# Expert outputs scattered by DMA to a table by token and rank, and the shared expert moved into the router's time

## The chip, the cores and the metric

The kernel runs on one core of one Trainium2 chip. The metric is the device time of one execution in microseconds (us), as the median of several. Lower is better. In this kernel the engines are used so: TensorE (PE) for matrix products and transposes, VectorE (DVE) and ScalarE (ACT) for element-wise work and for carrying products out of PSUM, GpSimd (POOL) for small element-wise work and for indirect DMAs, and SyncE (SP) for all other DMAs.

## What is computed

The reference is a two-layer decoder on 1024 tokens of width 256. Only the last sublayer, a mixture of experts, is touched by the change. Cut to what matters:

```python
logits = xf @ w_router.T                       # 1024 x 64
top_vals, top_idx = jax.lax.top_k(logits, 4)
w_tok = softmax(top_vals)
# per expert: its first 32 tokens in order of token number (C = 32)
x_ec = xf[tok_ec]                              # 64 x 32 x 256
g = silu(x_ec @ w_gate); u = x_ec @ w_up       # 256 -> 192
y = (g * u) @ w_down                           # 192 -> 256
combined = zeros.at[tok_ec].add(y * w_ec)      # each token: the sum of up to 4 experts
combined += (silu(xf @ w_sh_gate) * (xf @ w_sh_up)) @ w_sh_down   # the shared expert, all tokens
```

Everything is float32. The four weight sums of one token come from four different experts, so a token's rank (0 to 3, its position in the top four) names one of its contributions uniquely.

## The kernel before

The whole decoder is one program. Each engine has its own list of instructions, written out by hand, and semaphores (`S(name)`) order them; nothing is scheduled by a compiler. Tokens lie in 8 tiles of 128 (`NT`), and the 64 experts are taken in 16 groups of four (`NG`); a group has 4 x 32 = 128 rows, one for each place of its experts. The weights of two experts are one transfer of 1.18 MB into a slot, so a group uses two slots and 2.36 MB. There are 10 slots (`SLOTS`); 8 are filled early in the program, 2 when the normed rows have been written (L377), and each pair is filled again when the group that used it has been multiplied (L381 to L386, which wait for `F_yP`).

The last stage goes like this:

- The normed rows go to a DRAM table `h_dram` (L376). PE makes the logits, DVE takes the top eight and their positions (L1721, L1724), makes one-hot masks of the top four (L1731 to L1734) and the softmax weights `f_wG` (L1738 to L1741), which SP writes beside the rows (L380). PE counts tokens for each expert (L940, 36 products), DVE compares the counts with the places (`compare`, L1772), PE adds the comparisons (`places`, L947), and DVE makes token numbers of them (`tokens`, L1779 to L1782). A gather on POOL (L482) fetches the 128 rows of a group, each with its 64 weights.
- The order of PE's work is the loop over `units` (L1039): 8 units of the shared expert, one for each tile of tokens, and then the 16 groups. A shared unit is an up product into bank 0 or 1 (L931), Silu on ACT (L1286), a product with the other half on DVE (`hidden`, L1744), a turn (L957), and a down product into the accumulators of the stream in banks 4 to 7 (L970). A group has the turn of its gathered rows (`x_turn`, L978), its up product (L988), its turn of the hidden rows, and its down product (L1000) into bank 3. Up products run one unit ahead. The first shared units' up products run early; everything else of the shared expert starts after the first `places`.
- ACT carries each group's result out, times its weights (`y_rows`, L1275). DVE splits it into three bf16 parts (`parts`, L1816 to L1819) and makes a one-hot matrix of 128 x 1024 from the token numbers (L1806). PE multiplies the two (`to_tokens`, L1019): 8 tiles x 3 parts = 24 products for each group, all added up in banks 4 to 7. In its iteration a group's `to_tokens` is that of two groups before.
- Weights come late in some groups: the places of groups 4 to 15 are found inside the loop, at groups 1, 3 and 5 (`PLACES_AT`, four groups each time).
- At the end DVE adds the four banks to the stream (L1840) and SP writes the result (L389).

Of the kernel before, what the change touches and what calls it, by code (L numbers as in the profile page):

```python
# [21 lines left out]
NT = 8  # L22
# [50 lines left out]
def program(nc, x, ctx_in, w256, w64, wup, wfc, bcol, brow, cst, factors, experts, shdown, out):  # L73
    with ExitStack() as ctx:
# [155 lines left out]
        xg = take(4 * (D + NE), shape="p (b d) -> p b d", b=4)  # L230
# [4 lines left out]
        yg = take(2 * D, shape="p (b d) -> p b d", b=2)  # L235
        yr = take(2 * D, shape="p (b d) -> p b d", b=2)
        y3 = take(2 * 3 * D, BF16, "p (b r d) -> p b r d", b=2, r=3)
        f_to = take(4 * TOK, BF16, "p (b n) -> p b n", b=4)
        f_num = take(TOK)
        f_wG = take(NT * NE, shape="p (t e) -> p t e", t=NT)  # L240
# [5 lines left out]
        f_pw = take(8, shape="p (b n) -> p b n", b=2)  # L246
        f_last = place[0]
        f_oh = take(NT * 4 * NE, BF16, "p (t k e) -> p t k e", t=NT, k=4)
        f_oh2 = take(NT * 2 * NE, BF16, "p (t k e) -> p t k e", t=NT, k=2)
        QE = NE // 4  # L250
        f_cmp = take(2 * NT * QE * CAP, BF16, "p (b t e c) -> p b t e c", b=2, t=NT, c=CAP)
        f_end = place[0]
        in_arena = [ar[:, ARENA - (i + 1) * PAIR:ARENA - i * PAIR] for i in range((ARENA - f_last) // PAIR)]
# [13 lines left out]
        pw = sb("pw", [P, NG])  # L267
# [6 lines left out]
        h_dram = nc.dram_tensor("h_dram", (TOK, D + NE), F32, kind="Internal").ap()  # L274
# [8 lines left out]
        PLACES_AT = (1, 3, 5)  # L283
# [13 lines left out]
        ROUND = 3  # L297
        block = ctx.enter_context(nc.Block())
# [36 lines left out]
        def _(sp):  # L335
# [21 lines left out]
            sp.dma_start(W[:, :, n:W_ALL], w256[:, :, n:W_ALL]).then_inc(S("wB_in"), 16)  # L357
            sp.dma_start(shd[:], shdown).then_inc(S("shd_in"), 16)
# [21 lines left out]
            sp.dma_start(h_rows[:, :, D:D + NE], f_wG).then_inc(S("h_out"), 16)  # L380
            for g in range(NG):  # L381

                for i in range(SLOTS + 2 * g, min(SLOTS + 2 * g + 2, NE // 2)):
                    if i % 2 == 0:
                        sp.wait_ge(S("F_yP"), g + 1)
                    sp.dma_start(slots[i % SLOTS], experts[i]).then_inc(S(f"slot{i % SLOTS // 2}"), 16)  # L386
            for t in range(NT):
                sp.wait_ge(S("F_x"), t // 2 + 1)
                sp.dma_start(out[t], xs[:, t, :]).then_inc(S("out"), 16)  # L389
            sp.wait_ge(S("out"), 16 * NT)  # L390

        @block.gpsimd
        def _(pool):
            pool.memset(eps[:, 0:1], 1e-5).then_inc(S("eps"), 1)
            pool.memset(eps[:, 1:2], 1e-6).then_inc(S("eps"), 1)
            pool.memset(eps[:, 2:3], MAGIC8).then_inc(S("eps"), 1)

            pool.wait_ge(S("cst_in"), 16)
            pool.tensor_scalar(a_tb, cs[:, C_COLS["kc"][0]:C_COLS["kc"][0] + 2 * P], A_SCALE, None,
                               ALU.mult).then_inc(S("A_v0"), 1)  # L400

            pool.wait_ge(S("ctxT"), 4)
            pool.memset(heads(a_v, AH, AC)[:, :, :, AC:AC + 1], 1.0).then_inc(S("A_v0"), 1)

            pool.wait_ge(S("A_v0"), 2)
            pool.memset(a_v[:, :, AH * (AC + 1):], 0.0).then_inc(S("A_v0"), 1)
# [15 lines left out]
            pool.memset(heads(b_v, BH, BD)[:, :, :, BD:BD + 1], 1.0).then_inc(S("B_v0"), 1)  # L422
            pool.wait_ge(S("B_v0"), 1)
            pool.memset(b_v[:, :, BH * (BD + 1):], 0.0).then_inc(S("B_v0"), 1)
# [7 lines left out]
            pool.memset(e_k4[:, :, :, 3, :], 0.0).then_inc(S("E_0"), 1)  # L432
# [23 lines left out]
            pool.memset(e_q4.rearrange("p b t h r d -> p (b t h) r d")[:, :, 3, :], 0.0).then_inc(S("E_0"), 1)  # L456
# [6 lines left out]
            for n in range(NT * EH):  # L463
# [8 lines left out]
            pool.wait_ge(S("F_num"), 1)  # L472
            pool.iota(f_num, [[1, TOK]], base=0, channel_multiplier=0,
                      allow_small_or_imprecise_dtypes=True).then_inc(S("F_num"), 1)

            pool.wait_ge(S("h_out"), 32)
            for g in range(NG):
# [4 lines left out]
                pool.indirect_dma_start(xg[:, g % 4, :], None, h_dram,  # L482
                                        bass.IndirectOffsetOnAxis(ap=toki[:, g:g + 1], axis=0)
                                        ).then_inc(S(f"F_xg{g % 4}"), 16)


        @block.tensor
        def _(pe):
# [121 lines left out]
            pe.wait_ge(S("A_v0"), 3)  # L610
# [77 lines left out]
            pe.wait_ge(S("B_v0"), 2)  # L688
# [124 lines left out]
            pe.wait_ge(S("E_0"), 2)  # L813
# [122 lines left out]
            for t in range(2):  # L936
                shared_up(t, t)
            pe.wait_ge(S("F_mask"), 1)
            pe.wait_ge(S("F_cb"), 2)
            for a in range(NT):  # L940
                for b in range(a + 1):
                    i = mm(bank(3)[:, 64 * a:64 * a + 64], f_oneb if b < a else f_utb, f_mask[:, b, :],
                           b == 0, b == a)
            i.then_inc(S("F_lgP"), 1)
            pe.wait_ge(S("shd_in"), 16)

            def places(q, groups=range(4)):  # L947

                pe.wait_ge(S("F_cmp"), 1 if groups.stop == 1 else 2 * (q + 1) + 1)
                for g in groups:  # L950
                    for t in range(NT):
                        i = mm(bank(3)[:, 2 * (4 * q + g):2 * (4 * q + g) + 1],
                               f_cmp[:, q % 2, t, 4 * g:4 * g + 4, :].rearrange("p e c -> p (e c)"), f_oneb[:, 0:1],
                               t == 0, t == NT - 1)
                i.then_inc(S("F_tokP"), 1)

# [13 lines left out]
            def shared_down(n, t):  # L970
# [5 lines left out]
                   skip_group_check=True).then_inc(S("F_shP"), 1)  # L976

# [22 lines left out]
            def experts_down(n, g):  # L1000
                if g >= 1:
                    pe.wait_ge(S("F_y"), g)
                pe.wait_ge(S("F_toki"), 2 + sum(g >= at for at in PLACES_AT))
# [15 lines left out]
            def to_tokens(g):  # L1019

                pe.wait_ge(S("F_y3"), g + 1)
                pe.wait_ge(S("F_to"), g + 1)
                for t in range(NT):
                    for r in range(3):
                        i = mm(to_stream(t), f_to[:, g % 4, tok(t)], y3[:, g % 2, r, :],
                               False, g == NG - 1 and r == 2, skip_group_check=True)
                    if g == NG - 1 and t % 2:
                        i.then_inc(S("F_allP"), 1)
                if g < NG - 1:
                    i.then_inc(S("F_toP"), 1)  # L1030

            def up(n):
                if n >= 2:
                    pe.wait_ge(S("F_hh"), n - 1)
                (experts_up if units[n][0] == "experts" else shared_up)(n, units[n][1])

            pe.wait_ge(S("F_df"), 1)
            places(0, range(1))
            for n, (kind, g) in enumerate(units):  # L1039
                for g1 in gathered_at(n):  # L1040
                    x_turn(g1, n)
                if 0 < n < len(units) - 1:
# [4 lines left out]
                if 1 <= n <= NT:  # L1047
                    shared_down(n - 1, n - 1)
                if n == 3:
                    places(0, range(1, 4))  # L1050
                if kind == "experts":
                    if g in PLACES_AT:
                        pe.wait_ge(S("F_y"), g)
                        places(PLACES_AT.index(g) + 1)
                    if g >= 2:
                        to_tokens(g - 2)
                    pe.wait_ge(S("F_hT"), n + 1)
                    experts_down(n, g)
            for g in (NG - 2, NG - 1):
                to_tokens(g)  # L1060
# [3 lines left out]
        def _(act):  # L1064
# [196 lines left out]
            act.wait_ge(S("F_df"), 1)  # L1261
            act.activation(f_wG, f_wG, ACT.Exp).then_inc(S("F_ex"), 1)

# [6 lines left out]
            def y_rows(g):  # L1270
                act.wait_ge(S("F_yP"), g + 1)
                act.wait_ge(S("F_pw"), g + 1)
                if g >= 2:
                    act.wait_ge(S("F_y3"), g - 1)
                copy(yg[:, g % 2, :], bank(3)[:, (g % 2) * D:(g % 2) * D + D], "F_y", pw[:, g:g + 1])  # L1275
# [6 lines left out]
            for n, (kind, g) in enumerate(units):  # L1282
# [3 lines left out]
                act.activation(sg[:, n % 2, :], bank(n % 2)[:, 0:HID], ACT.Silu).then_inc(S("F_silu"), 1)  # L1286
                if 1 <= n <= NT:
                    shared_T(n - 1)
                if n > NT:
                    y_rows(g - 1)  # L1290
                for g1 in gathered_at(n):
                    x_T(g1)
            y_rows(NG - 1)
# [3 lines left out]
        def _(dve):  # L1297
# [72 lines left out]
            dve.wait_ge(S("A_v0"), 3)  # L1370
# [346 lines left out]
            dve.memset(f_oneb, 1.0).then_inc(S("F_cb"), 1)  # L1717
            dve.wait_ge(S("F_lgP"), 1)
# [10 lines left out]

            with nc.allow_low_precision("zeros and ones"):  # L1730
# [3 lines left out]
                dve.tensor_tensor(f_mask, f_oh2[:, :, 0, :], f_oh2[:, :, 1, :], ALU.add).then_inc(S("F_mask"), 1)  # L1734

            dve.wait_ge(S("F_ex"), 1)
            dve.wait_ge(S("F_mask"), 1)
            link(dve.tensor_tensor(f_wG, f_wG, f_mask, ALU.mult))  # L1738
            link(dve.tensor_reduce(wsm[:, 0, :], f_wG, AX.X, ALU.add))
            link(dve.reciprocal(wsm[:, 1, :], wsm[:, 0, :]))  # L1740
# [3 lines left out]
            def hidden(n):  # L1744

                dve.wait_ge(S("F_silu"), n + 1)
                if n >= 2:
                    dve.wait_ge(S("F_hTP"), n - 1)
                b = bank(n % 2)
                i = dve.tensor_tensor(hg[:, n % 2, 0:HID], sg[:, n % 2, :], b[:, HID:2 * HID], ALU.mult)  # L1750
# [179 lines left out]
```

## Time and profile before

| what | value |
|---|---|
| median of 3 runs | 691.26 us (690.36 to 691.62) |
| the profiled execution, its own time | 691.34 us |
| its span, first to last instruction | 689.5 us |
| PE, DVE, ACT, POOL busy | 557.2, 492.4, 385.8, 133.2 us |
| DMA | 67.52 MB moved |
| mean granted TensorE clock | 0.944 |

The span is one profiled execution, 1.84 us shorter than that execution's own time. Times in the trace count from the start of the span. The last stage (from the logits on) fills some 145 us of it. Busy shares are averages over stages that have different limits, so the stage is read by itself: by windows, by the timeline of each engine, and by the chain of work that ended last. The granted clock is a share of 2.4 GHz: 1.00 is 2.4 GHz, 0.50 is 1.2 GHz.

### The profile page before, as it was taken

How to read it: one execution, taken by the hardware profiler on the slowest of the kernel's cores; microseconds unless marked ns; L12 is line 12 of the kernel's file. 1: busy time of each engine (PE TensorE's matmuls, PEld its weight loads, DVE VectorE, ACT ScalarE, POOL GpSimd, SP SyncE). 2: the span in 40 equal slices, each digit the busy share in tenths (PEclk: the TensorE clock that was granted, in tenths of full speed). 3: DMA queues.
4: the chain of work that ended last, by engine and by line, in shares of the span. 5: the costliest groups of instructions: out<-in, count | busy, mean ns of one | idle time of the engine just before them, and what ended most of it. 6: DMA issues, size and time to landing. Idle time of an engine off the chain costs nothing.

```text
span 689.5 us, 14714 instructions
## 1 busy us (share of the span) xinstructions
PE 557.2 (81%) x5717; PEld 350.4 (51%) x5717; DVE 492.4 (71%) x979; ACT 385.8 (56%) x731; POOL 133.2 (19%) x212
## 2 busy tenths in 40 slices
PE   3977889979799598965787776777777589699997
PEld 3334557646677464664444333333336454365555
DVE  4283553476588878679799999999993754584554
ACT  2135555825766464366799999999993312111110
POOL 1051223015200580030111111111110011241100
PEclk9998999999899899989699999999998879899999
DMA  6700000030000000000762545555551511799931
GB/s 219 252 1 1 1 1 1 2 122 1 1 3 5 1 0 1 0 1 1 300 250 32 93 93 91 95 93 95 92 96 28 199 27 29 303 348 395 416 165 62
DMA packets 71043, 67.52 MB, mean 98 GB/s; under 512 B 60992, under 2 KB 65600, under 8 KB 66496
## 3 DMA queue, kind: packets, MB, share of 16 engines
q1 hardware_dynamic: 70208, 63.97, 30.3%
q0 software_dynamic: 768, 2.62, 1.2%
q8 instruction: 46, 0.75, 0.5%
q14 instruction: 21, 0.17, 0.1%
HBM read 50.58 MB, written 2.36 MB: 77 GB/s over the span
## 4 chain that ended last, share of the span: by engine, by line
PE 52%; DVE 18%; issue 12%; ACT 9%; DMA 5%; POOL 4%; SPq 0%; ACTq 0%; DVEq 0%; POOLq 0%
PE ps L490 40%; ACT ar L1248 4%; DMA ar<-ar 3%; DVE ar L1675 3%; PE ps L498 3%; PE ps L872 2%; PE ps L585 2%; ACT ar L329 2%; ACT ar L1066 2%; DVE ar L331 2%; POOL ar L411 1%; DMA ar<-in_ctx 1%; DVE ar L1396 1%; PE ps L723 1%; PE ps L985 1%
## 5 line engine op out<-in xcount | busy, mean ns | idle before, releaser
L490 PE MATMUL ps<-ar 128*128 128x16 f16 (+11 forms) x3932 | 330.3, 288 | 74.8 <-ACT ar L329 30.3
L490 PEld LDWEIGHTS ps<-ar 128*128 128x128 f16 (+4 forms) x3932 | 183.7, 127 | 194.3 <-issue 92.6
L1675 DVE TENSOR_REDUCE ar<-ps 128x1 f32<-128x1024 f32 x128 | 154.6, 1222 | 5.1 <-PE ps L490 3.8
L1248 ACT ACTIVATE ar<-ps,ar 128x1024 uint16<-128x1024 f32 x128 | 153.7, 1202 | 7.0 <-POOL ar L466 3.0
L1066 ACT ACTIVATE ar<-ps 128x512 f32<-128x512 f32 (+3 forms) x88 | 49.9, 604 | 37.7 <-PE ps L916 9.7
L466 POOL TENSOR_SCALAR ar<-ar 128x1 f32<-128x1 f32 x128 | 33.9, 265 | 173.5 <-DVE ar L1675 173.5
L1112 ACT ACTIVATE ar<-ps,ar 128x128 f32<-128x128 f32 x128 | 34.7, 383 | 41.1 <-DVE ar L1422 41.1
L872 PE MATMUL ps<-idb,ar 128*128 128x128 bf16 x608 | 55.7, 221 | 1.5 <-ACT ar L1248 1.5
L1422 DVE TENSOR_REDUCE ar<-ps 128x8 f32<-128x1024 f32 x16 | 19.6, 1225 | 41.9 <-PE ps L490 41.9
L482 POOL DMA_INDIRECT ar<-h_dram,toki x16 | 23.6, 1474 | 92.9 <-DVE pw L1803 60.8
L1066 ACT ACTIVATE ar<-ps,pw 128x256 f32<-128x256 f32 x16 | 7.6, 473 | 60.6 <-PE ps L490 60.6
L1177 ACT ACTIVATE ar<-ps 128x1024 f32<-128x1024 f32 x32 | 31.0, 1021 | 14.1 <-PE ps L490 14.1
L872 PEld LDWEIGHTS ps<-idb,ar 128*128 128x128 bf16 x608 | 36.0, 98 | 3.9 <-ACT ar L1248 3.0
L490 PE MATMUL ps<-hT,W 128*128 128x512 f32 (+1 forms) x80 | 35.4, 598 | 0.0
L1757 DVE COPY ar<-ps 128x256 f32<-128x256 f32 x16 | 6.8, 425 | 37.6 <-PE ps L964 37.6
L411 POOL TENSOR_TENSOR ar<-ar 128x512 f32<-128x512 f32 x16 | 20.3, 1269 | 67.1 <-DVE ar L1396 66.9
L331 DVE COPY ar<-ps 128x256 uint32<-128x256 uint32 x76 | 31.1, 409 | 2.1 <-PE ps L872 2.1
L490 PE MATMUL ps<-W,hT 128*128 128x256 f32 (+2 forms) x128 | 32.1, 401 | 0.1
L329 ACT ACTIVATE ar<-ps 128x256 uint32<-128x256 uint32 x76 | 28.4, 374 | 0.7 <-PE ps L872 0.7
L498 PE MATMUL ps<-cs,hrow 128*128 128x128 f32 x96 | 18.7, 375 | 11.4 <-DVE hrow L1327 8.5
L1286 ACT ACTIVATE ar<-ps 128x192 f32<-128x192 f32 x24 | 7.8, 330 | 33.6 <-PE ps L490 33.6
L490 PEld LDWEIGHTS ps<-W,hT 128*128 128x128 f32 x128 | 21.9, 200 | 6.4 <-issue 2.9
(193 smaller groups left out, 772.1 us busy)
## 6 DMA issues: line engine op xcount, KB each, us to landing
ar<-in_experts SPq DMA_DIRECT2D x23, 1152.0 KB, 8.8
W<-in_experts SPq DMA_DIRECT2D x6, 1152.0 KB, 10.2
ctx_place<-in_experts SPq DMA_DIRECT2D x3, 1152.0 KB, 11.2
W<-in_w SPq DMA_DIRECT2D x1, 3264.0 KB, 12.9
ar<-in_factors SPq DMA_DIRECT2D x1, 2048.0 KB, 8.0
ar<-ar SPq DMA_TRANSPOSE x104, 2.5
xs<-in_x SPq DMA_DIRECT2D x1, 1024.0 KB, 5.6
ar<-in_ctx SPq DMA_DIRECT2D x1, 1024.0 KB, 8.5
```

The costliest lines, as they stand in the source:

```text
L329: eng.activation(o, i, ACT.Copy).then_inc(S("E_uTs"), 1)
L331: eng.tensor_copy(o, i).then_inc(S("E_uT"), 1)
L411: pool.tensor_tensor(a_q[:, p % 8, 512 * (p // 8):512 * (p // 8) + 512], a_rt[:, p % 2, 0, :], a_rt[:, p % 2, 1, :], ALU.add).then_inc(S(" ...
L466: pool.tensor_scalar(e_bi[:, n:n + 1], e_nm[:, n:n + 1], e_sq[:, t, h:h + 1], LN255, ALU.mult, ALU.add).then_inc(S("E_bi"), 1)
L490: return pe.matmul(o, l, r, start=start, stop=stop, **kw)
L498: i = pe.transpose(bank(first + 2 * c + k)[:, tok(t % 4)], src[:, t, k * P:(k + 1) * P], ident)
L872: i = pe.transpose(bank(b).bitcast(BF16)[:, tok(k - ks[0])], e_u[:, n % NU, tok(k)].bitcast(BF16), idb[:])
L1066: return act.activation(o, i, ACT.Copy, scale=scale).then_inc(S(n), 1)
L1112: i = act.activation(a_p[:, b % 2, h, :], bank(4 + g)[:, tok(j)], ACT.Exp, bias=a_nm[:, b, h:h + 1])
L1177: act.activation(b_e[:, n % 4, :, :], bank(2 * (n % 3), 2).rearrange("p (h n) -> p h n", h=8), ACT.Exp, scale=BD ** -0.5).then_inc(S("B_e" ...
L1248: act.activation(e_u[:, n % NU, :], bank(2 * (n % 3), 2), ACT.Exp, bias=e_bi[:, n:n + 1], scale=e_sq[:, t, h:h + 1], accum_out=e_sum[:, n: ...
L1675: dve.tensor_reduce(e_nm[:, n:n + 1], bank(2 * (n % 3), 2), AX.X, ALU.max, negate=True).then_inc(S("E_nm"), 1)
```

## The change

1. A table `y_dram` in DRAM has one row of 256 floats for each token and rank (4096), and 128 more rows for places without a token. It is zeroed early in the program by one DMA of 4 MB. Each group's result, times its weights, is scattered to it by an indirect DMA on POOL; the row number is 4 x token + rank. At the end eight DMAs read the table back, four ranks of a token side by side (512 KB for each tile of tokens); DVE adds two ranks to the other two, PE adds the last two by a product with the identity, and DVE adds that to the stream. The one-hot matrices, the bf16 parts and `to_tokens` are gone. A scatter waits for the scatter before it. The ranks lie beside the weights in `h_dram`, so rows gathered are 384 floats and not 320.
2. The shared expert's units start as soon as the logits' differences are made, between the steps of the router, and no longer after the first `places`. `compare` and `places` of groups 4 to 7 run before the first group, those of 8 to 11 at group 1, those of 12 to 15 at group 3. The Exp of the router comes after the first two Silus.
3. A group's down product moves behind the next group's up product and turn. With the arena space that comes free there are 12 slots, 4 of them filled at L377.

The diff, cut to its core:

```diff
-        PLACES_AT = (1, 3, 5)
+        PLACES_AT = (1, 3)
@@ SP
+            sp.wait_ge(S("eps"), 4)
+            sp.dma_start(y_dram[0:4 * TOK, :].rearrange("(p r) d -> p r d", p=P),
+                         shd[:, 0, :].unsqueeze(1).to_broadcast([P, 4 * TOK // P, D])).then_inc(S("out"), 16)
+            sp.wait_ge(S("out"), 16)
             sp.dma_start(shd[:], shdown).then_inc(S("shd_in"), 16)
...
-            sp.dma_start(h_rows[:, :, D:D + NE], f_wG).then_inc(S("h_out"), 16)
+            sp.dma_start(h_rows[:, :, D:D + 2 * NE], f_wr).then_inc(S("h_out"), 16)
...
+            for b in range(4):
+                sp.wait_ge(S(f"F_ys{b}"), 16 * NG // 4)
+            for t in range(NT):
+                sp.dma_start(f_in[:, t, :], y_dram[4 * P * t:4 * P * (t + 1), :].rearrange("(p r) d -> p (r d)", r=4)
+                             ).then_inc(S(summands(t)[0]), 16)
@@ POOL
+            def scatter(g):
+                pool.wait_ge(S("F_y"), g + 1)
+                pool.wait_ge(S("F_pw"), g + 1)
+                if g:
+                    pool.wait_ge(S(f"F_ys{(g - 1) % 4}"), 16 * ((g - 1) // 4 + 1))
+                pool.indirect_dma_start(y_dram, bass.IndirectOffsetOnAxis(ap=f_dest[:, g:g + 1], axis=0),
+                                        yg[:, g % 4, :], None).then_inc(S(f"F_ys{g % 4}"), 16)
+            for g in range(NG + 6):
+                if g < NG:
+                    gather(g)
+                if g >= 6:
+                    scatter(g - 6)
@@ PE
+            def shared(n):
+                turn_hidden(n)
+                if n + 2 < NT:
+                    pe.wait_ge(S("F_hh"), n + 1)
+                    shared_up(n + 2, n + 2)
+                if n >= 1:
+                    shared_down(n - 1, n - 1)
...
+            pe.wait_ge(S("F_df"), 1)
+            shared(0)
+            pe.wait_ge(S("F_cb"), 3)
             for a in range(NT):
                 for b in range(a + 1):
                     i = mm(bank(3)[:, 64 * a:64 * a + 64], f_oneb if b < a else f_utb, f_mask[:, b, :],
...
-            def to_tokens(g):
-                for t in range(NT):
-                    for r in range(3):
-                        i = mm(to_stream(t), f_to[:, g % 4, tok(t)], y3[:, g % 2, r, :],
+            def add_ranks(t):
+                pe.wait_ge(S("F_to"), t + 1)
+                pe.wait_ge(S("F_x"), 1 + t // 2)
+                for r in range(2):
+                    i = mm(to_stream(t), ident, f_in[:, t, r * D:(r + 1) * D], t % 2 == 0 and r == 0,
...
+            shared(1)
             places(0, range(1))
+            for n in range(2, NT):
+                if n == NT - 1:
+                    x_turn(0, n)
+                    up(NT)
+                    pe.wait_ge(S("F_xgT"), 1)
+                shared(n)
+                if n == 3:
+                    places(0, range(1, 4))
+                if n == 5:
+                    places(1)
+            for g in range(NG):
+                n = NT + g
                 for g1 in gathered_at(n):
                     x_turn(g1, n)
+                if g + 1 < NG:
                     up(n + 1)
                 turn_hidden(n)
+                if g in PLACES_AT:
+                    places(PLACES_AT.index(g) + 2)
+                if g == 0:
+                    shared_down(NT - 1, NT - 1)
+                else:
+                    experts_down(n - 1, g - 1)
+            experts_down(NT + NG - 1, NG - 1)
+            for t in range(NT):
+                add_ranks(t)
@@ DVE, router
+            hidden(0)
             (one-hot masks, L1731 to L1734)
+            hidden(1)
             (f_wG times mask, its sum)
+                link(dve.tensor_tensor(f_oh3, f_oh[:, :, 2, :], f_oh[:, :, 3, :], ALU.add))
+            link(dve.scalar_tensor_tensor(f_rank, f_oh3, 2.0, f_oh2[:, :, 1, :], ALU.mult, ALU.add))
@@ DVE, for each group
-                dve.tensor_scalar(f_to[:, g % 4, :], f_num, tokr[:, g:g + 1], None,
-                                  ALU.is_equal).then_inc(S("F_to"), 1)
+                link(dve.scalar_tensor_tensor(f_to[:, 0, g:g + 1], tokr[:, g:g + 1], 4.0, f_pr[:, g, 1:2], ALU.mult,
+                                              ALU.add))
+                dve.tensor_copy(f_dest[:, g:g + 1], f_to[:, 0, g:g + 1]).then_inc(S("F_pw"), 1)
-            def parts(g):
@@ DVE, end
+            for t in range(NT):
+                dve.wait_ge(S(summands(t)[0]), summands(t)[1])
+                dve.tensor_tensor(f_in[:, t, 0:2 * D], f_in[:, t, 0:2 * D], f_in[:, t, 2 * D:4 * D],
+                                  ALU.add).then_inc(S("F_to"), 1)
+                if t % 2 and t > 1:
+                    stream(t // 2 - 1)
+            stream(NT // 2 - 1)
```

Not printed above: DVE carries out the shared expert's sums of two tiles at each of groups 4 to 7; ACT's `y_rows` of a group comes after the Silu two groups later.

## Rows read from the trace of the kernel before

**Rows 1.** The page: the span.

```profile
span 689.5 us, 14714 instructions
```

**Rows 2.** Windows: PE, PEld, DVE, ACT, POOL busy, granted clock, DMA share, GB/s.

```profile
546.00:550.00 4.00, 1.09 (x4) 0.34 (x2) 3.93 (x16) 1.85 (x2) 0.00 (x0) 1.00 0.89 368
550.00:556.00 6.00, 2.10 (x36) 1.95 (x36) 5.69 (x10) 0.61 (x3) 0.00 (x0) 0.62 0.15 37
556.00:562.00 6.00, 5.80 (x21) 3.29 (x22) 4.67 (x9) 1.10 (x3) 2.11 (x1) 0.53 0.16 41
...
630.00:660.00 30.00, 30.00 (x308) 17.25 (x300) 15.27 (x50) 5.38 (x15) 3.76 (x4) 1.00 1.01 417
660.00:664.00 4.00, 4.00 (x46) 2.83 (x42) 3.05 (x10) 0.33 (x1) 0.00 (x0) 1.00 0.47 193
```

**Rows 3.** Chain of work that ended last (start, us, what), from the logits on.

```profile
556.20 0.36 PE ps L490 x8
...
590.93 4.86 DMA ar<-h_dram,toki
...
630.86 3.76 PE ps L490 x40
```

**Rows 4.** Groups of instructions by line and form, 540 to 690 us: busy us, mean ns.

```profile
L490 PE MATMUL ps<-ar 128*128 128x256 bf16 x384 | 44.4, 273 | 0.0
...
L1772 DVE TENSOR_TENSOR ar<-ar 128x2048 bf16<-128x2048 bf16 x6 | 13.7, 2286 | 0.0
```

**Rows 5.** Timeline of SP: start, us, what it issued.

```profile
585.17 18.59 SPq L386 DMA_DIRECT2D ar<-in_experts  x5
...
646.51 6.72 SPq L386 DMA_DIRECT2D ar<-in_experts  x4
683.94 3.79 SPq L389 DMA_DIRECT2D out<-xs  x8
```

**Rows 6.** Two other windows, columns as in rows 2.

```profile
334.00:354.00 20.00, 15.98 (x192) 9.91 (x192) 18.78 (x27) 19.15 (x38) 3.18 (x12) 0.86 1.01 424
...
540.00:544.00 4.00, 4.00 (x33) 4.00 (x32) 0.96 (x3) 1.88 (x2) 0.00 (x0) 0.85 0.95 278
```

**Rows 7.** Timeline of PE in the shared expert and the first groups.

```profile
551.76 2.10 PE L490 MATMUL ps<-ar 128*128 128x64 bf16 x36 [4.67 <-DVE ar L1734]
...
559.86 2.06 PE L490 MATMUL ps<-shd,ar 128*128 128x256 f32 x4
561.85 1.56 PE L490 MATMUL ps<-W,hT 128*128 128x384 f32 x4
...
564.62 1.56 PE L490 MATMUL ps<-W,hT 128*128 128x384 f32 x4
...
580.09 0.44 PE L985 MATMUL ps<-cs,ar 128*128 128x128 f32 x2
581.05 1.50 PE L490 MATMUL ps<-ar 128*32 128x384 f32 x16 [0.52 <-issue]
...
583.90 1.21 PE L490 MATMUL ps<-ar 128*32 128x256 f32 x16
```

**Rows 8.** Timeline of DVE: in the router, and at the end.

```profile
551.81 0.69 DVE L1738 TENSOR_TENSOR ar<-ar 128x512 f32<-128x512 f32 x1
...
555.96 0.35 DVE L1750 TENSOR_TENSOR ar<-ar,ps 128x192 f32<-128x192 f32 x1
...
683.23 2.65 DVE L1840 TENSOR_TENSOR xs<-xs,ps 128x512 f32<-128x512 f32 x4 [1.31 <-PE ps L490]
```

**Rows 9.** The gathers (L482): ns of POOL (min/median/max), and issue to landing.

```profile
L482 POOL DMA_INDIRECT ar<-h_dram,toki x16: 940/944/2897, 558.0 to 651.6; - x16
...
DMA to landing us min/median/max: 2.9/6.1/9.4
```

**Rows 10.** DMA issues: KB of one, median us to landing.

```profile
out<-xs SPq DMA_DIRECT2D x8, 128.0 KB, 1.8
```

**Rows 11.** Two windows where PE is busy half of the time, columns as in rows 2.

```profile
516.00:520.00 4.00, 1.85 (x37) 1.30 (x36) 2.11 (x5) 3.35 (x8) 0.53 (x2) 1.00 0.51 102
520.00:524.00 4.00, 2.12 (x28) 1.58 (x28) 0.29 (x1) 0.51 (x2) 0.00 (x0) 0.59 0.21 43
```

More of the change, by code:

```diff
@@ L297, in program, with summands @@
         ROUND = 3
+        def summands(t):
+            if t < SLOTS // 2:
+                return f"slot{t}", 16 * sum(i % SLOTS // 2 == t for i in range(NE // 2)) + 16
+            return (("h_out", 48), ("x_in", 32))[t - SLOTS // 2]
         block = ctx.enter_context(nc.Block())
@@ L976, in shared_down, with places @@
                    skip_group_check=True).then_inc(S("F_shP"), 1)
+            def shared(n):
[5 more added lines that the diff above has]
+                    shared_down(n - 1, n - 1)
+            pe.wait_ge(S("shd_in"), 16)
+            for t in range(2):
+                shared_up(t, t)
+            pe.wait_ge(S("F_df"), 1)
+            shared(0)
+            pe.wait_ge(S("F_cb"), 3)
+            pe.wait_ge(S("F_cb"), 2)
+            for a in range(NT):
+                for b in range(a + 1):
+                    i = mm(bank(3)[:, 64 * a:64 * a + 64], f_oneb if b < a else f_utb, f_mask[:, b, :],
+                           b == 0, b == a)
+            i.then_inc(S("F_lgP"), 1)
+            def places(q, groups=range(4)):
+                pe.wait_ge(S("F_cmp"), 1 if groups.stop == 1 else 2 * (q + 1) + 1)
+                for g in groups:
+                    for t in range(NT):
+                        i = mm(bank(3)[:, 2 * (4 * q + g):2 * (4 * q + g) + 1],
+                               f_cmp[:, q % 2, t, 4 * g:4 * g + 4, :].rearrange("p e c -> p (e c)"), f_oneb[:, 0:1],
+                               t == 0, t == NT - 1)
+                i.then_inc(S("F_tokP"), 1)
             def x_turn(g, turned):
@@ L1002, in experts_down @@
                     pe.wait_ge(S("F_y"), g)
-                pe.wait_ge(S("F_toki"), 2 + sum(g >= at for at in PLACES_AT))
+                pe.wait_ge(S("F_toki"), 3 + sum(g + 1 >= at for at in PLACES_AT))
                 b = n % 2
@@ L1046, in _ @@
                 turn_hidden(n)
[L1047 to L1060, printed above, removed]
+                if g in PLACES_AT:
+                    pe.wait_ge(S("F_y"), g - 1)
+                    places(PLACES_AT.index(g) + 2)
[3 more added lines that the diff above has]
+                    experts_down(n - 1, g - 1)
+            pe.wait_ge(S("F_hT"), NT + NG)
+            experts_down(NT + NG - 1, NG - 1)
+            for t in range(NT):
+                add_ranks(t)
         @block.scalar
@@ L1717, in _, with hidden @@
             dve.memset(f_oneb, 1.0).then_inc(S("F_cb"), 1)
+            def hidden(n):
+                dve.wait_ge(S("F_silu"), n + 1)
+                if n >= 2:
+                    dve.wait_ge(S("F_hTP"), n - 1)
+                b = bank(n % 2)
+                i = dve.tensor_tensor(hg[:, n % 2, 0:HID], sg[:, n % 2, :], b[:, HID:2 * HID], ALU.mult)
+                if units[n][0] == "experts":
+                    i = dve.tensor_tensor(hg[:, n % 2, HID:D], sg[:, n % 2, P:HID], b[:, HID + P:2 * HID], ALU.mult)
+                i.then_inc(S("F_hh"), 1)
             dve.wait_ge(S("F_lgP"), 1)
@@ L1742, in _ @@
                               ALU.mult).then_inc(S("F_wG"), 1)
[L1744 to L1750, printed above, removed]
-                if units[n][0] == "experts":
-                    i = dve.tensor_tensor(hg[:, n % 2, HID:D], sg[:, n % 2, P:HID], b[:, HID + P:2 * HID], ALU.mult)
-                i.then_inc(S("F_hh"), 1)
             def hidden_T(n):
@@ L1785, in _ @@
             compare(0, range(NT), range(4))
-            hidden(0)
+            hidden(2)
             tokens(0, range(1))
-            hidden(1)
             compare(0, half[0], range(4, QE))
-            hidden(2)
+            hidden(3)
             compare(0, half[1], range(4, QE))
-            hidden(3)
+            hidden(4)
             tokens(0, range(1, 4))
-            for n in range(4, NT):
-                hidden(n)
-            dve.wait_ge(S("F_num"), 2)
+            compare(1, half[0])
@@ L1798, in place_weights @@
+            hidden(5)
+            compare(1, half[1])
+            hidden(6)
+            tokens(1)
+            hidden(7)
+            compare(2, half[0])
+            compare(2, half[1])
             def place_weights(g):
                 dve.wait_ge(S(f"F_xg{g % 4}"), 16 * (g // 4 + 1))
-                link(dve.tensor_tensor(f_pw[:, g % 2, :], xg[:, g % 4, D + 4 * g:D + 4 * g + 4], const("pm"), ALU.mult))
-                dve.tensor_reduce(pw[:, g:g + 1], f_pw[:, g % 2, :], AX.X, ALU.add).then_inc(S("F_pw"), 1)
@@ L1822, in _ @@
             place_weights(0)
-            compare(1, half[0])
             for g in range(NG):
@@ L1827, in _ @@
                 hidden_T(n)
-                if g:
-                    parts(g - 1)
                 if g in PLACES_AT:
-                    tokens(PLACES_AT.index(g) + 1)
+                    tokens(PLACES_AT.index(g) + 2)
                 if g + 1 < NG:
                     place_weights(g + 1)
-                if g < 5:
-                    compare((g + 3) // 2, half[(g + 1) % 2])
-            parts(NG - 1)
-            for b in range(NT // 2):
-                dve.wait_ge(S("F_allP"), b + 1)
-                v = xs[:, 2 * b:2 * b + 2, :].rearrange("p t d -> p (t d)")
-                dve.tensor_tensor(v, v, bank(4 + b), ALU.add).then_inc(S("F_x"), 1)
+                if g in (1, 2):
+                    compare(3, half[g - 1])
+                if 4 <= g < 8:
+                    b = g - 4
+                    dve.wait_ge(S("F_shP"), 2 * b + 2)
+                    v = xs[:, 2 * b:2 * b + 2, :].rearrange("p t d -> p (t d)")
+                    dve.tensor_tensor(v, v, bank(4 + b), ALU.add).then_inc(S("F_x"), 1)
+            for t in range(NT):
+                dve.wait_ge(S(summands(t)[0]), summands(t)[1])
[4 more added lines that the diff above has]
+            stream(NT // 2 - 1)
 def _tables():
```

140 lines of the change are left out of this document (59 added, 81 removed).

## The prediction

> **What bounds the kernel now.** The stages before the logits are untouched but for a DMA of zeros, so I read the last 145 us of the span of 689.5 us [rows 1]. I read the windows first, then the chain of waits, then the groups by form, and last SP's timeline, because the bytes still to be moved are what a faster PE runs into.
>
> The windows show four stretches [rows 2]. From 546 to 556 us PE is busy 3.2 of 10 us, waiting for DVE's router steps, and its granted clock falls to 1.2 GHz until about 562. Then come the shared units at full clock. Then PE stands still once, from 590.9 to 595.8, for a gather [rows 3]. From 596 on PE is never idle. In the chain of waits a group takes 5.92 us (the pieces of 3.76 us follow each other at that distance [rows 3]); the reader should see that nearly all of them are PE. Of a group's 5.92 us, 24 bf16 products are `to_tokens`: 384 of them [rows 4] at 2.61 us for a group's 24, by the distance between one group's first and its down product.
>
> That looks like PE as the only limit, and it isn't. In the window 630 to 660 the DMA share is 1.01 at 417 GB/s [rows 2]. A window in which only weights are loaded, with nothing short of data, shows 1.01 and 424 GB/s [rows 6], so 417 to 424 is what the queues give and not what PE asks for. A group's 2.36 MB of weights and 0.164 MB of gathered rows take 2.52 / 0.418 = 6.0 us, a little more than PE's 5.92. Refills start with the first group's down product at 585.2 [rows 5], and the last lands at 660 + 0.47 x 4 = 661.9 [rows 2]. The end, some 28 us later, belongs to PE, which has three to four groups to work off.
>
> So two limits lie on top of each other: 5.92 us of PE and 6.0 us of DMA for each group. The change takes only the first away.
>
> **The change part by part.** I follow the new path in time: when the first refill goes out, how long the refills take, and what comes after the last.
>
> *Front, to the first down product (585.1 before).* DVE's chain to the first `places` gets two `hidden` of 0.35 us and two rank steps of at most 0.69 [rows 8]: 1.8 to 2.1 us more, so the first `places` runs at 558.1 and not at 556.2 [rows 3]. PE does two turns, two ups and one down of the shared expert before it. After it come five more shared units at 2.77 us (561.85 to 564.62 [rows 7]) less one up of 1.5; the other `places` of the first eight groups, 0.6 + 0.9; 1.5 us in which PE waits for `hidden` behind `compare`s of 2.29 us [rows 4]; the gathered turn with the first group's up, 2.5 (0.96 from 580.09 to 581.05, then 1.5 [rows 7]); the last shared unit, 1.4. That is 577.4. Iteration 0 is the same work as from 580.09 to 583.90, 3.8 us. Iteration 1, which now comes before the first down product, has two gathered turns (1.4), an up (1.4), a turn (0.3), four groups' `places` (0.9), `tokens` on DVE, for which bank 3 has to wait (0.7), and the down product, 1.2 [rows 7]. Sum: 558.1 + 12.4 + 1.5 + 1.5 + 2.5 + 1.4 + 3.8 + 5.9 = 587.1. The clock could still fall around 551; I put 0.4 us on it (1.7 us lost, one in four). First refill 587.5, 2.4 later than before: the half-clock time that goes is given back by the `places` and the group that now lie ahead. The bound from below is 586, with no DVE wait; from above 590, with the fall of the clock and a longer `compare`.
>
> The stall of 4.9 us [rows 3] goes, since those places are found earlier; what is late next is a slot of weights. The gathers of 384 floats are covered by the two iterations between a gather and its turn.
>
> *The refills.* With 12 slots, 20 transfers are left and not 22: 23.6 MB. Nine gathers of 0.197 MB and about 12 scatters of 0.131 MB share the queues: 3.4 MB. The sum of 27.0 MB at 418 GB/s is 64.6 us. The scatters write 1 KB rows to DRAM; the nearest row is the window in which the normed rows go out in 1 KB pieces, 278 GB/s [rows 6]. By it 12 scatters cost 5.7 us and not 3.8. I take 66.5 us; the ends are 64 (424 GB/s, writes free) and 69 (the rate of the first 30 us of refills before, 392 GB/s). PE needs only 5.92 - 2.61 = 3.3 us for a group plus waits, so it has used up its six resident groups 16 us in and waits for weights from then on, at 6.6 us a group. DMA always has three groups in its queue. With the first 1 us to start: last weights at 587.5 + 1 + 66.5 = 655.0.
>
> *After the last weights.* Up product 1.4, turn 0.3, then three down products (13, 14, 15) of 1.2 with turns and ACT's copies between: 6.6 us; 1 us more for a low clock in part of it. The down product of group 13 is at +3.0, its rows at +3.6. Its scatter, and then 14 and 15, run one behind the other, each waiting for the landing of the one before. No scatter is in the trace. The nearest rows are the gathers, 2.9 us from issue to landing when nothing else runs and 6.1 in the median [rows 9], and writes of the same 128 KB by SP, 1.8 us [rows 10]. I take 3.2 plus 0.3 of waking. From +4.1: 3 x 3.5 is +14.5 with rounding, 669.5. Bounds: 3 x 2.1, and 3 x 6.4.
>
> The Trainium skill (DMA: Bandwidth & Descriptors, Anatomy of one DMA) fits a software-generated transfer as about 2.0 us plus bytes over 436 GB/s, 2.3 us for 128 KB, and says that waiting for the target memory's receipt is most of it, heaviest where that is HBM. By its figure the chain of three would end 2.7 us sooner; the trace's own gathers of 160 KB, at 2.9 and not 2.4, speak for more than the fit.
>
> Reading back: 4.19 MB at 424 GB/s is 9.9 us, and 1.8 before the first bytes arrive: last tile at 681.2, first at 672.7. DVE adds a tile in 0.69 [rows 8], faster than they come (1.25). PE has stood for 10 us and starts at the low clock, where two products of 256 columns took 2.0 us (559.86 to 561.85) against 1.15 at the full one [rows 7]. It got its clock back after some 5 us of work there. So 2.2 tiles in the first 4.5 us, from 673.5, and the other 5.8 at 1.15: 684.7, 2.7 us later than with a full clock all along. Then DVE 0.8 [rows 8] and the last two writes, 0.9 of issue and 1.8 to land, 0.3 to the end of the span: 688.5.
>
> *What is hidden.* The zeros: 4 MB behind the weights of the first layers at about 21 us; at 278 GB/s they take 15 us, and SP has nothing more to issue before 124 us. If that cover went, 15 us at most. The two more slots land at about 555, before the weights of the router are written. The stream's first four additions on DVE (2.8 us) lie in groups where PE waits.
>
> *The sum.* 587.5 + 67.5 + 14.5 + 11.7 + 3.5 (PE's lag) + 3.8 (DVE and writes) = 688.5. Before, it was 689.5, so PE's 16 x 2.61 = 42 us turn into 1.0 us. Most goes because DMA keeps 6 us a group; of what was left (the last down product ends at 662.6 and not at about 679) the scatters' chain and the table's reading take 16 back. With 1.84 us outside the span: **690.3 us**.
>
> **The rivals.**
>
> *PE was the real limit and sets the pace again.* 3.3 us a group: the weights would have to come at 760 GB/s. The rows that show a share of 1.01 at 424 exclude it [rows 6]. It would give 690.3 less 20, about 670 us; chance 0.03.
>
> *Cheap scatters and a full clock: faster.* Refills in 64 us, a scatter at 2.3, and PE at the full clock through the end: -2.5 - 3.6 - 2.0, about 682 to 686 us. For it: small writes by SP land in 1.8 [rows 10]. Against it: PE was busy 1.85 of 4 us, and then the clock fell [rows 11], which is about the load that it gets while it waits for weights. By the skill's fit above it would be 687.6 from that term alone. Chance 0.20.
>
> *The chain of scatters is the new bound: slower.* Under full queues gathers took 6.1 us to land, up to 9.4 [rows 9], and a group comes each 6.6 us. A scatter may start only when the one before has landed. Above 6.3 us of landing the chain falls behind, by 1 to 2.5 us for each group; at the last weights two or three more scatters are queued, each 3.5 us. POOL holds the next gather in the same order, so PE gets late too. That gives 697 to 700 us. For it: it is a write to DRAM, and the queue of weights is deeper than before. Against it: once the queues were steadily full, gathers took 6.1. Chance 0.27.
>
> **How the numbers follow.** A measurement of this kernel can tell about 0.2% (1.4 us) from no change: 689.9 to 692.6 is the same. The main case has 0.50 and its own range is 687 to 694; its centre is nearly at an edge, so it gives 0.17 to faster, 0.20 to the same and 0.13 to slower. The two fast rivals give 0.23 to faster, the slow one 0.27 to slower. Faster 0.40, same 0.20, slower 0.40. The range, 682 to 699, takes in both middle rivals and leaves out the first and the tails. Cases of both signs are likely; 690.3 is that of the likeliest.
>
> **What would show it.** In the new profile: a first refill at 587 to 588; a DMA share of 1.0 without a gap over 65 us and up products that wait for slots from about the sixth group on; the last weights near 655; three scatters in a row after the last down product, 3.5 us apart; 4 MB read in 12 us; PE's first two tiles at the low clock. The forecast is wrong if scatters slow the weights by more than their bytes, if the chain of scatters is behind at the last weights, or if PE doesn't wait for weights at all.

## The result, and the profile after

| | median, us | ratio to the kernel before | 95% interval |
|---|---|---|---|
| before | 691.22 | | |
| changed | 696.12 | 1.0083 | 1.0065 to 1.0102 |

The change makes the kernel slower by 0.8%, some 5.7 us. The forecast was 690.3, a hair faster, with 682 to 699 as its range: the time lies in the range, on the side of the rival in which the chain of scatters is the new bound (697 to 700).

The profiled execution took 699.82 us, with a span of 697.8; it is 3.7 us above the median. Most of that lies ahead of the change: SP writes the normed rows at 542.50, and at 539.38 before. Part of it goes with PE's granted clock, 0.79 on average from 104 to 120 us and 0.89 before: at 120 us the trace is 1.5 us behind. In the seven kernels below the clock was 1.00 there. So times of this trace are compared from the first refill on. The zeros cost nothing: up to 102 us POOL's instructions stand at the same times to 0.2 us in both traces, and the five variants below that write the same zeros reach the normed rows at 538.3 to 539.9.

SP's timeline after (start, us, what it issued); it answers to [rows 5]:

```profile
590.46 10.42 SPq L402 DMA_DIRECT2D ar<-in_experts  x5
...
645.07 0.43 SPq L402 DMA_DIRECT2D ctx_place<-in_experts  x1
679.98 4.04 SPq L406 DMA_DIRECT2D ar<-y_dram  x8
688.84 7.11 SPq L410 DMA_DIRECT2D out<-xs  x8
```

The windows after (PE, PEld, DVE, ACT, POOL busy, granted clock, DMA share, GB/s); they answer to [rows 2]:

```profile
600.00:650.00 50.00, 34.76 (x296) 10.42 (x288) 13.46 (x60) 8.65 (x24) 13.75 (x14) 0.81 1.01 420
650.00:655.00 5.00, 2.30 (x18) 0.70 (x18) 0.00 (x0) 0.75 (x2) 1.96 (x2) 0.85 1.01 415
655.00:660.00 5.00, 5.00 (x46) 1.62 (x46) 1.49 (x8) 1.41 (x4) 0.99 (x1) 0.81 0.25 94
...
665.00:680.00 15.00, 2.15 (x32) 0.49 (x24) 0.27 (x1) 0.95 (x2) 4.60 (x5) 0.69 0.12 44
680.00:685.00 5.00, 0.47 (x1) 0.47 (x2) 0.69 (x1) 0.00 (x0) 0.00 (x0) 0.50 0.83 281
```

The reader should see four things. The first refill is at 590.46 and the queues are full (1.01, 420 GB/s) until about 656; the last transfer of weights, issued at 645.07, lands 12.1 us later, at 657.2. PE is busy 35 of 50 us there, where it was busy all the time before. Then come 15 us, 665 to 680, in which PE (2.15 us busy) and DMA (a share of 0.12) have hardly any work. And the end, from 680 to 697.8, is the table's reading and adding.

POOL's timeline says what fills the 15 us. Of the 16 scatters (L509), these are the ones around the last weights:

```profile
644.40 0.99 POOL L509 DMA_INDIRECT y_dram<-ar,f_dest  x1 [4.58 <-DMA y_dram<-ar,f_dest]
645.69 0.97 POOL L500 DMA_INDIRECT ar<-h_dram,toki  x1 [0.30 <-issue]
651.56 0.99 POOL L509 DMA_INDIRECT y_dram<-ar,f_dest  x1 [4.90 <-DMA y_dram<-ar,f_dest]
652.86 0.97 POOL L500 DMA_INDIRECT ar<-h_dram,toki  x1 [0.30 <-issue]
658.12 0.99 POOL L509 DMA_INDIRECT y_dram<-ar,f_dest  x1 [4.29 <-DMA y_dram<-ar,f_dest]
661.56 0.98 POOL L509 DMA_INDIRECT y_dram<-ar,f_dest  x1 [2.46 <-ACT ar L1115]
664.75 0.97 POOL L509 DMA_INDIRECT y_dram<-ar,f_dest  x1 [2.20 <-ACT ar L1115]
667.94 0.97 POOL L509 DMA_INDIRECT y_dram<-ar,f_dest  x1 [2.22 <-DMA y_dram<-ar,f_dest]
671.12 0.97 POOL L509 DMA_INDIRECT y_dram<-ar,f_dest  x1 [2.21 <-DMA y_dram<-ar,f_dest]
674.31 0.97 POOL L509 DMA_INDIRECT y_dram<-ar,f_dest  x1 [2.21 <-DMA y_dram<-ar,f_dest]
677.49 0.97 POOL L509 DMA_INDIRECT y_dram<-ar,f_dest  x1 [2.21 <-DMA y_dram<-ar,f_dest]
```

Seven scatters start after the last weights, the first two 3.4 us apart and the others 3.19. Before that they are 7.3 us apart: nine from 593.10 to 651.56. Two lines name ACT as what released the scatter (661.56 and 664.75), but both scatters start 0.8 us after the landing of the one before, as the others do. The times to landing of those nine, and of the seven that follow:

```profile
DMA to landing us min/median/max: 5.8/6.4/7.6
...
DMA to landing us min/median/max: 2.4/2.4/2.6
```

In the chain of work that ended last, the step from one to the next is landing, then some 0.8 us of POOL's own queue (0.04 + 0.53 + 0.04 + 0.17; below "waking"):

```profile
615.77 6.74 DMA y_dram<-ar,f_dest
622.53 0.04 POOLq L508
622.57 0.53 issue
623.10 0.04 POOLq L499
623.14 0.17 issue
623.31 6.29 DMA y_dram<-ar,f_dest
```

PE's waits in the groups (586 to 665 us; us in total, times, longest) are for gathered rows (L1029 is the turn of them), which stand behind a waiting scatter on POOL, and none is for weights:

```profile
PE ps L1029 <- DMA ar<-h_dram,toki: 17.9, 7, 5.0
PE ps L523 <- DVE toki L1837: 1.4, 2, 0.8
```

### The profile page after: what moved, and what is told of

It reads as the page before. It is cut to its first block, busy times and chain, and to the rows that moved or that the text cites. A ratio compares the mean times of both kernels' runs of the same rounds, so it can differ in the third digit from the quotient of the medians.

```text
span 697.8 us, 14000 instructions
## 1 busy us (share of the span) xinstructions
PE 536.2 (77%) x5365; PEld 322.0 (46%) x5365; DVE 474.2 (68%) x945; ACT 388.1 (56%) x732; POOL 146.7 (21%) x228
## 4 chain that ended last, share of the span: by engine, by line
PE 40%; DVE 17%; DMA 14%; issue 14%; ACT 9%; POOL 4%; SPq 1%; POOLq 0%; ACTq 0%; DVEq 0%
PE ps L523 30%; DMA y_dram<-ar,f_dest 8%; ACT ar L1297 4%; DVE ar L1725 3%; PE ps L531 3%; DMA ar<-ar 2%; PE ps L905 2%; PE ps L618 2%; ACT ar L341 2%; ACT ar L1115 2%; DVE ar L343 1%; POOL ar L433 1%; DMA ar<-y_dram 1%; DMA ar<-in_ctx 1%; DVE ar L1446 1%
## 5 line engine op out<-in xcount | busy, mean ns | idle before, releaser
L523 PE MATMUL ps<-ar 128*128 128x16 f16 (+12 forms) x3548 | 295.6, 299 | 69.5 <-ACT ar L341 29.8
L523 PEld LDWEIGHTS ps<-ar 128*32 128x32 f32 (+6 forms) x3548 | 147.0, 131 | 190.0 <-issue 93.2
L1161 ACT ACTIVATE ar<-ps,ar 128x128 f32<-128x128 f32 x128 | 34.8, 383 | 42.3 <-DVE ar L1472 42.3
L500 POOL DMA_INDIRECT ar<-h_dram,toki x16 | 21.8, 1364 | 46.0 <-DMA h_dram<-ar 24.5
L509 POOL DMA_INDIRECT y_dram<-ar,f_dest x16 | 15.8, 985 | 56.7 <-DMA y_dram<-ar,f_dest 51.8
L531 PE MATMUL ps<-cs,hrow 128*128 128x128 f32 x96 | 18.5, 372 | 11.4 <-DVE hrow L1377 8.5
L523 PE MATMUL ps<-W,ar 128*32 128x384 f32 (+3 forms) x128 | 25.9, 468 | 0.6 <-issue 0.6
L618 PE MATMUL ps<-cs,ar 128*128 128x128 f32 x128 | 18.8, 295 | 8.7 <-issue 7.0
## 6 DMA issues: line engine op xcount, KB each, us to landing
ar<-in_experts SPq DMA_DIRECT2D x23, 1152.0 KB, 12.1
y_dram<-shd SPq DMA_DIRECT2D x1, 4096.0 KB, 22.8
W<-in_w SPq DMA_DIRECT2D x1, 3264.0 KB, 12.1
```

The lines of the kernel that those rows point to most:

```text
L523: return pe.matmul(o, l, r, start=start, stop=stop, **kw)
L531: i = pe.transpose(bank(first + 2 * c + k)[:, tok(t % 4)], src[:, t, k * P:(k + 1) * P], ident)
L618: i = pe.transpose(bank(g % 2)[:, tok(j)], a_p[:, b % 2, 4 * g + j, :], ident)
L1161: i = act.activation(a_p[:, b % 2, h, :], bank(4 + g)[:, tok(j)], ACT.Exp, bias=a_nm[:, b, h:h + 1])
```

## The experiments

The theory: the chain of scatters costs what was lost. A scatter may start when the one before has landed, 6.4 + 0.8 us under full queues, against some 6.6 us in which the weights of a group come. The rivals: the writes slow the weights by more than their bytes, or the front gained less than it should.

**Two tables, and four.** The scatters go to tables in turn, and each waits for the one before in its own table.

```diff
-                if g:
-                    pool.wait_ge(S(f"F_ys{(g - 1) % 4}"), 16 * ((g - 1) // 4 + 1))
-                pool.indirect_dma_start(y_dram, ...
+                if g >= 2:
+                    pool.wait_ge(S(f"F_ys{(g - 2) % 4}"), 16 * ((g - 2) // 4 + 1))
+                pool.indirect_dma_start(y_drams[g % 2], ...
```

> The changed kernel with two tables: even groups scatter to the one, odd groups to the other, and a scatter waits for the one two before, not the one before. Only the first table is read back, so the contributions of the odd groups are left out of the result; the bytes scattered and read are those of the changed kernel. Theory (the chain of scatters bounds the end: each lands 6.4 us after its issue under the full queue of weights and starts 0.8 us after the one before has landed, 7.3 us a group against 6.6 for the weights, so seven are left when the last weights land): with two in flight the chain keeps up, only groups 13 to 15 are left after the last weights, the table is complete some 11 us after them and not 23.7, and the time falls by about 12.5 us from 696.1 to 683 to 685. Rival (the scatters' writes slow the weights, or the front is late): nothing changes, 695 to 697.

> As with two tables, but four, and a scatter waits for the one four before; only the first table is read back, so three quarters of the experts' contributions are left out. Theory: the chain is no limit any more with two, so four give the same time within 1 us, 682.5 to 685. If the order of POOL's queue (gathers behind a waiting scatter) were what costs, four would be faster than two by several us.

Measured: 687.35 us with two (ratio to before 0.9950, 0.9929 to 0.9970), 686.37 with four (0.9916, 0.9885 to 0.9946). The chain is the cause: with it lifted 9 us come back, and the rival, 695 to 697, falls. The second step adds 1 us by the medians and 2.3 by the ratios; the intervals overlap. The gain is smaller than the 12.5 expected, and both times lie above their expected ranges. With two tables PE waits for weights and hardly for gathers (586 to 665 us):

```profile
PE ps L524 <- DMA ar<-in_experts: 7.5, 3, 3.1
PE ps L524 <- DMA ctx_place<-in_experts: 5.1, 2, 3.0
PE ps L524 <- DMA W<-in_experts: 3.2, 2, 2.1
...
PE ps L1030 <- DMA ar<-h_dram,toki: 0.8, 1, 0.8
```

Its last scatters and the reading, POOL's and SP's timelines:

```profile
660.34 0.97 POOL L510 DMA_INDIRECT y_dram<-ar,f_dest  x1 [5.03 <-ACT ar L1116]
662.35 0.97 POOL L510 DMA_INDIRECT y_dram<-ar,f_dest  x1 [1.04 <-ACT ar L1116]
664.20 0.97 POOL L510 DMA_INDIRECT y_dram<-ar,f_dest  x1 [0.88 <-ACT ar L1116]
```

```profile
588.08 10.64 SPq L403 DMA_DIRECT2D ar<-in_experts  x5
...
666.68 4.16 SPq L407 DMA_DIRECT2D ar<-y_dram  x8
```

From first refill to reading: 78.6 us, and 89.5 with the chain, 10.9 less. Part of the difference to 12.5 is that the chain had also kept scatters out of the time of the weights, nine and not thirteen: its last weights landed 66.7 us after the first refill, here 68.3 (637.72 + 18.7 = 656.4).

**One scatter.**

```diff
-                if g >= 6:
+                if g - 6 == NG - 1:
                     scatter(g - 6)
```

SP reads the table when this scatter has landed, and ACT's `y_rows` wait for no scatter.

> The changed kernel with the scatter of the last group alone; the contributions of groups 0 to 14 never reach the table and are left out. Theory: the chain is gone, and 1.6 to 2 MB of writes less lie beside the weights, so the last weights land 3 to 5 us sooner than with the chain alone lifted: 678 to 681. Rival (the writes slow the weights by much more than their bytes): below 675. Rival (the scatters cost nothing, the time went elsewhere): 693 or more.

Measured: 682.61 us (0.9871, 0.9831 to 0.9910), 3.8 us below four tables and above the 678 to 681 expected. With four tables thirteen scatters start before the last weights land: 1.70 MB, 4.1 us at 418 GB/s. The writes don't slow the weights measurably beyond their bytes: with all scatters the queues moved 419 GB/s from 598 to 650 us (two tables and four alike), and with none among the weights 419 from 598 to 648. The rival below 675 falls.

**The front alone.** The kernel before with the changed order of the front. On PE, for one:

```diff
+            pe.wait_ge(S("F_df"), 1)
+            shared(0)
             (36 counting products)
-            for n, (kind, g) in enumerate(units):
+            shared(1)
+            places(0, range(1))
+            for n in range(2, NT):
+                ...
+                shared(n)
+                if n == 5:
+                    places(1)
```

> The kernel before with the second part of the change alone: the shared expert's units between the router's steps, the places of groups 4 to 7 before the first group, those of 8 to 11 and 12 to 15 at groups 1 and 3. One-hot products, 10 slots and the place of the down product stay. Theory: PE gets to its uninterrupted stretch about 7 us earlier (no stall of 4.9 us for a gather, 2.5 us of half clock gone), weights arrive just in time at 6.0 us a group against PE's 5.9, and the time falls to 683 to 686. Then the scatters alone cost 10 to 13 us. Rival (the weights are the limit behind it): the gain of the front is lost again to waits for slots, 689 to 691.

Measured: 682.62 us (0.9872, 0.9836 to 0.9908). The theory holds, and this is the fastest kernel with a whole result: 1.3% faster than the kernel before, 2.1% faster than the changed one. So the change is a front that gains 8 to 9 us, and a rest that costs some 14: the scatters with the table, and the third part (the later down product, the two slots more). SP's timeline:

```profile
581.99 14.75 SPq L386 DMA_DIRECT2D ar<-in_experts  x5
...
676.09 3.78 SPq L389 DMA_DIRECT2D out<-xs  x8
```

The first refill comes 3.2 us before that of the kernel before [rows 5], the outputs 7.9 us before.

No run separates the third part of the change. The traces show both sides of it: from the writing of the normed rows to the first refill it is 43.2 us here (538.82 to 581.99) and 48.0 in the changed kernel (542.50 to 590.46). What differs up to there is mainly the later down product and the steps for the ranks. In return two transfers of weights fewer are left, 2.36 MB or 5.6 us at 418 GB/s. And even with a single scatter (682.61) the changed kernel is no faster than the front alone, though its PE has no one-hot products to do.

**The earlier places alone.** The kernel before with `places(1)` in its sixth shared unit and the later ones at groups 1 and 3.

> The kernel before with the earlier places alone (those of groups 4 to 7 before the first group, 8 to 11 at group 1, 12 to 15 at group 3); the shared expert stays behind the first places. The front alone took 8 us off (690.6 to 682.6). If the gather's stall of 4.9 us is the larger part of that, this gives 4 to 5 us: 685.5 to 687, and the shared expert's earlier start the rest. Rival (the idle and the half clock between the router's steps were the cost): 689 to 690.5.

Measured: 687.84 us against 692.27 of the kernel before in the same session (0.9953, 0.9916 to 0.9989). That is 3.2 us by the ratio (0.8 to 5.8) and 4.4 by the medians, of the 8.8 that the ratio of the front alone gives; as a share of the front's gain it lies between the two expectations, nearer to the theory. From the writing of the normed rows to the first output, the single profiles give 144.6 us before, 140.5 here and 137.3 with the front alone, so 4.0 of 7.3. The earlier places give a third to a half of the gain; the split isn't settled to better than 2.5 us.

**Half of the refills.**

```diff
-                    sp.dma_start(slots[i % SLOTS], experts[i]).then_inc(S(f"slot{i % SLOTS // 2}"), 16)
+                    if i % 2 == 0:
+                        sp.dma_start(slots[i % SLOTS], experts[i]).then_inc(S(f"slot{i % SLOTS // 2}"), 16)
```

> The changed kernel (one table, the chain as it is) with only every second refill of weights: 10 transfers and not 20 after the first down product; two experts of each group from the seventh on keep older weights, so their part of the result is left out. It asks whether a scatter's 6.4 us to landing belongs to the full queue. Theory: the queue is empty half of the time, scatters land in 2.5 to 4.5 us, the chain keeps a pace of 3.3 to 5.3 us, and the whole takes 674 to 682 us. Rival (a scatter takes 6.4 us whenever the engines are at work): the chain keeps 7.3 us and the time stays above 692.

Measured: 681.10 us (0.9868, 0.9813 to 0.9922). Among its first nine scatters, up to 635.4, the times to landing were:

```profile
DMA to landing us min/median/max: 2.4/5.1/7.6
```

They follow the queue: 7.6 for the scatter at 607.36 while it is full (share 0.97 to 1.00 from 604 to 612), 2.4 for the one at 635.40, before a gap (0.27 from 636 to 640). The rival, that a scatter takes 6.4 us whenever the engines work, falls. The pace of these nine is 5.6 us, slower than the 3.3 to 5.3 expected. The scatters still end late here (the last starts at 658.05, the last refill was issued at 629.22), so with half of the weights it is they, and not the weights, that the table waits for.

**One-hot products for the last groups.** Groups 0 to 8 are scattered, groups 9 to 15 use the one-hot products of the kernel before, and the table is read while they run.

```diff
+                if g - 3 >= G1:        # G1 = 9
+                    to_tokens(g - 3)
...
-                if g >= 6:
+                if 6 <= g < G1 + 6:
                     scatter(g - 6)
```

> The changed kernel with the scatter for groups 0 to 8 and the one-hot products of the kernel before for groups 9 to 15, in the 3 us of each group in which PE waits for weights; the table is read back as soon as the ninth scatter has landed. The whole result is computed. Theory: no scatter is left when the last weights land (654 us into the span), the reading (12 us) hides behind the last groups, PE ends its last one-hot products some 15 us after the weights and then adds the eight tiles in 9 us: a span of 682 to 684, 683.5 to 686 us, about as fast as the front alone. If the reading slows the last weights by its full 10 us, 690 or more.

Measured: 696.14 us (1.0063, 1.0028 to 1.0097). The theory's sum was wrong. The table is read early, from 654.18, but the chain had held the gathers and with them PE. The chain of work that ended last runs from scatter to scatter up to 641.20, then through a gather, then through PE to the end:

```profile
642.50 6.56 DMA ar<-h_dram,toki
...
658.79 5.29 PE ps L532 x56
...
669.99 19.89 PE ps L532 x160
```

PE was busy 5.9 of the 10 us up to 650, and then without a pause but 1.2 us to 690. The one-hot products of all 7 groups lie there, from 653.98 on; none fell into the waits for which the theory had meant them. Here, taking the scatters off the end was no help while the chain still paced the gathers.

## Why the prediction was wrong

By its steps:

- *The front.* First refill 587.5 forecast. Measured 590.46 in the profile that began the stage 3.1 us late, and 588.08, 587.93, 587.86, 587.75 and 586.31 in the five variants with the same front. From the writing of the normed rows it is 48.0 to 49.5 us, and 48.1 forecast. The size was right. The stall of 4.9 us is gone, as forecast. That the gain of half-clock time is given back by the work that now lies ahead fits the front alone: with the down product in its old place the first refill comes 43.2 us after the rows. The clock stayed up from 546 to 562 in the changed kernel's profile (0.95 to 1.00), but each of the five variants has a window there with 0.67 to 0.75, so a fall is commoner than the one in four that I took; it moved the first refill by no more than the spread above.
- *The refills.* 67.5 us forecast from the first refill to the last weights; 66.7 in the changed kernel and 68.3 with the chain lifted. That DMA and not PE bounds the groups once the one-hot products are gone is shown by PE's waits for slots with two tables. The rival with PE at 3.3 us a group fell. The upper end, 69 us, was taken from 392 GB/s in the first 30 us of refills before; the trace has 300 from 585 to 615, and 367 from 604 to 630. Nothing hung on it.
- *The chain during the refills: the step that failed.* I took 6.1 us from the gathers [rows 9], compared it with 6.6, and put 0.3 us on POOL's waking. A scatter took 6.4 in the median and up to 7.6, the waking 0.8, so the period is 7.3, above the 6.6 of the weights. The rival named 6.3 us of landing as the point from which it decides, and 6.4 passed it. My main case had three scatters after the last weights and there were seven: 22.8 us from the last weights (657.2) to the reading and not 14.5. Two of its own signs of being wrong came: the chain was behind at the last weights, and PE waited for gathers and not once for weights. The rival had the mechanism, with the right place and the right effect on gathers and PE, but two or three more scatters in the queue where there were four; measured is 696.1, just below its 697 to 700. Its chance of 0.27 and the main case's 0.50 were the wrong way round. What tipped it was two numbers 3% apart (6.1 + 0.3 against 6.6), and half a microsecond of waking left out.
- *A scatter in empty queues.* 3.2 us to landing and 0.3 of waking taken, 2.4 and 0.8 measured: a period of 3.19 and not 3.5, so the two misses nearly cancel. The Trainium skill's fit (DMA: Bandwidth & Descriptors, Anatomy of one DMA), 2.0 us plus bytes over 436 GB/s or 2.3, agrees with the 2.4, and my preference for the gathers' 2.9 missed. With two tables the reading starts at 666.68 and the span ends at 685.2, where the forecast had 669.5 and 688.5. The period explains 0.9 us of that. Most of the rest is that with two tables the last three scatters don't wait for each other's landing (they start 2.0 and 1.9 us apart), which the forecast's chain doesn't have. So 687.35 is no measurement of the main case.
- *The reading and the end.* 19.0 us forecast (669.5 to 688.5), 17.8 in the changed kernel (679.98 to 697.8) and 18.5 with two tables. PE did start at the low clock: 0.50 from 680 to 685 in the windows above.

In the changed kernel's profile the steps add up: 3.0 us late at the first refill, 0.8 less for the refills, 8.3 more from the last weights to the reading, 1.2 less at the end, so 9.3 above the forecast span. The backlog of the chain is the one large miss; the 3.0 at the start are this one profile's, and the median is 5.8 above the forecast. That the time still lies within 682 to 699 is because the range took the rival in.

## What to carry to other kernels

Where a transfer waits for the landing of the one before, take its period as landing time under the load it will meet, plus the issuing engine's waking, and compare that with the pace of what feeds it; here a period 10% above it left seven scatters for the end, and the gathers on the same in-order queue were held at the same pace. A PE made cheaper pays little where the loads are as slow: here 42 us of products were removed, and DMA kept 6.6 us a group. And the parts of one change are worth timing apart, since the better one (the front, 1.3%) was hidden by the others.

## What was not expected of the hardware

The same scatter of 128 KB landed in 2.4 us in empty queues and in 5.8 to 7.6 beside a full stream of weights, while its bytes alone fill the queues for 0.36 us (a share of 0.12 over the 15 us from 665 to 680, five scatters). From a landing to the next scatter POOL took 0.8 us, in full queues and in empty ones; an indirect DMA that waited for nothing followed the one before by 0.3. And PE at 70% busy (34.8 of 50 us) in bursts was granted 0.81 on average, so part of its busy time was work at 1.2 GHz; up to 650 us that hid behind its waits for gathers.
